# Idle TensorE products behind the steps of the first group's attention, and a new interleaving

### Which function is being tuned?

```python
qkv = x @ Wqkv + bqkv                                  # 12 heads of 16, windows of 128 tokens
q = jnp.max(q.reshape(b, HEADS, nw, 2, n1 // 2, HEAD_DIM), axis=3)
attn = jax.nn.softmax(jnp.einsum('bhwqd,bhwkd->bhwqk', q * scale, k), axis=-1)
o = jnp.einsum('bhwqk,bhwkd->bhwqd', attn, v)
return o.transpose(0, 2, 3, 1, 4).reshape(b, nw * nq, DIM_OUT) @ Wproj + bproj
```

### What was edited?

A helper issues n products of the constant tile `aw_h[:, 0:128]` with 512 of its columns into bank 3, for the first group alone, and six steps of attention call it after their own products. Nothing reads the result; bank 3 is first used by the middle thread. The `ORDER` strings of all four engines are new as well: they run the same steps of each thread, interleaved otherwise.

```diff
--- before.py
+++ after.py
@@ ORDER: new strings for POOL, ACT, PE and DVE; the start of PE's @@
-                'A3 W2 A59 M7 A M4 A M3 A2 M2 A2 M2 A M4 A M2 A M A5 M6 A2 M3 A2 M2 A M A3 M6 A M5 A8 M5 A3 M A3 M2 A6 M4 A '
+                'A3 W2 A58 M3 A M4 A M4 A M5 A M3 A2 M A M3 A4 M A M A5 M5 A M A M2 A M A M2 A M A3 M6 A M5 A8 M5 A3 M A2 M A M '
...
@@ -883,6 +883,11 @@
 
                 return (x_h[:, q, c0:c0 + n], x_l[:, q, c0:c0 + n], x_d[:, q, c0:c0 + n], x_m[:, c0:c0 + n])
 
+            def keep_clock(g, n):
+                if g == 0:
+                    for _ in range(n):
+                        mm(bank(3), aw_h[:, 0:P], aw_h[:, 0:512], start=True, stop=True)
+
             def queries_keys_a(g, b):
                 yield
                 wait(e, x_lo, g, 2 * b + 2)
@@ -906,6 +911,7 @@
                 for w in range(W):
                     last = split_mm(bank(0, P, C * w, C * w + C), raw_x(b, P * w, P), weights(2 * C, C))
                 last.then_inc(t_vps.sem, 1)
+                keep_clock(g, 4)
 
             def out_transposed(g, b):
                 yield
@@ -913,6 +919,7 @@
                 for w in range(W):
                     last = tr(bank(0, HP * D, P * w, P * w + P), t_o[:, HP * w:HP * w + HP, :].rearrange("p a b -> p (a b)"), ident[:, :])
                 last.then_inc(t_oT.sem, 1)
+                keep_clock(g, 2)
 
             def out_projected(g, b):
                 yield
@@ -920,6 +927,7 @@
                 for s in range(2):
                     last = mm(bank(0, P, 0, C), t_ot[:, s, :, :], tproj[:, s, :], start=s == 0, stop=s == 1)
                 last.then_inc(t_y.sem, 1)
+                keep_clock(g, 1)
 
             def scores_in_halves(g, b):
 
@@ -961,6 +970,7 @@
                 for k in range(4):
                     last = tr(bank(T_BANK[c], P, P * k, P * k + P), t_p[:, 4 * c + k, :], ident[:, :])
                 last.then_inc(t_pT.sem, 1)
+                keep_clock(g, c)
 
             def weighted_values(g, b):
```

More of the change, by code:

```diff
@@ L287, in tower @@
             'POOL': (
-                'A21 M3 A7 M A2 M A2 M3 A6 M4 S2 M A2 S5 A3 S4 A S5 A M A S3 M A2 S8 A S3 A2 S10 M3 S8 A3 S A S2 M2 S3 M3 '
-                'S2 A3 S4 A4 S10 A M A S5 M S13 A S A M2 S M S8 A2 S5 M2 S3 M3 S6 M S2 M S5 M S3 M2 S9 M2 S29'
+                'A21 M3 A7 M2 A4 M3 A6 M2 S2 M2 A2 M S3 A S A2 S3 A2 S8 M A S A S3 M S A S2 A S4 A2 S11 M3 S8 A2 S A S A S2 '
+                'M2 S3 M3 S2 A3 S5 A3 S2 A S3 A S M2 S A S18 A S3 A S M S2 M2 S6 A2 S5 M2 S3 M3 S10 M2 S3 M S3 M2 S9 M2 S29'
             ),
             'ACT': (
[6 rows of a table removed]
[6 rows of a table added]
             ),
             'PE': (
[8 rows of a table removed]
[8 rows of a table added]
             ),
             'DVE': (
[10 rows of a table removed]
[10 rows of a table added]
             ),
```

### What did one profiled run look like?

One profiled execution on the slowest core, in us unless ns is written; L12 is line 12 of the kernel. 1 busy time (PEld: TensorE's weight loads), 2 busy tenths in 40 slices (PEclk: granted clock), 3 DMA queues, 4 the chain that ended last, 5 costly groups with the idle time before them and its releaser, 6 DMA issues.

```text
span 781.8 us, 13022 instructions
## 1 busy us (share of the span) xinstructions
PE 674.6 (86%) x4642; PEld 464.8 (59%) x4642; DVE 572.5 (73%) x1158; ACT 397.6 (51%) x668; POOL 296.5 (38%) x388
## 2 busy tenths in 40 slices
PE   5777599879789999799599997898799989859984
PEld 3566468768446774478265775586358647725542
DVE  3676776763577869975798759976763897479994
ACT  2485385254576443536865523655862352475521
POOL 4133113120055684542345945522414341234432
PEclk9967689879799999999899989999999999989996
DMA  6152302000000000000000000000000000000000
GB/s 212 41 200 96 123 26 82 15 14 2 1 13 3 13 15 1 0 15 2 21 15 15 0 1 1 2 2 2 21 1 1 1 1 1 1 21 0 1 1 20
DMA packets 8943, 19.60 MB, mean 25 GB/s; under 512 B 2057, under 2 KB 4777, under 8 KB 8113
## 3 DMA queue, kind: packets, MB, share of 16 engines
q1 hardware_dynamic: 7152, 15.63, 5.7%
q10 hardware_dynamic: 1728, 3.15, 1.4%
HBM read 17.20 MB, written 1.57 MB: 24 GB/s over the span
## 4 chain that ended last, share of the span: by engine, by line
PE 59%; DVE 22%; issue 10%; ACT 5%; POOL 3%; DMA 1%; DVEq 0%; SPq 0%; POOLq 0%
PE ps L856 6%; PE ps L860 5%; PE ps L859 5%; PE ps L857 5%; PE ps L858 5%; DVE scan_arena L1642 5%; PE ps L1165 4%; DVE ps L1632 3%; PE ps L1117 3%; PE ps L1092 3%; PE ps L1079 3%; PE ps L1108 3%; PE ps L950 2%; PE ps L937 2%; PE ps L962 2%
## 5 line engine op out<-in xcount | busy, mean ns | idle before, releaser
L562 POOL TENSOR_TENSOR scan_arena<-scan_arena,s_x 128x512 f32<-128x512 f32 x96 | 121.8, 1269 | 122.3 <-ACT scan_arena L779 122.2
L1642 DVE TENSOR_TENSOR_SCAN scan_arena<-scan_arena,ps 128x512 f32<-128x512 f32 x96 | 116.9, 1218 | 2.7
L769 ACT ACTIVATE scan_arena<-s_dt,a_all 128x512 f32<-128x512 f32 x96 | 68.6, 718 | 91.2 <-DVE scan_arena L1642 90.8
L1632 DVE SCALAR_TENSOR_TENSOR ps<-ps,ra_all,scan_arena 128x512 f32<-128x512 f32 x96 | 72.3, 753 | 29.2 <-PE ps L860 17.5
L856 PE MATMUL ps<-x_h,sw_h 128*128 128x512 f16 x192 | 76.4, 398 | 19.0 <-DVE scan_arena L1642 11.3
L857 PE MATMUL ps<-x_l,sw_h 128*128 128x512 f16 x192 | 76.0, 396 | 0.0
L858 PE MATMUL ps<-x_h,sw_l 128*128 128x512 f16 x192 | 75.4, 393 | 0.0
L859 PE MATMUL ps<-x_d,sw_d 128*128 128x512 f16 x192 | 74.8, 390 | 0.0
L860 PE MATMUL ps<-x_e,sw_d 128*128 128x512 f16 x192 | 74.8, 390 | 0.0
L554 POOL TENSOR_TENSOR scan_arena<-scan_arena 128x512 f32<-128x512 f32 x44 | 55.9, 1270 | 49.6 <-DVE scan_arena L1650 49.5
L1650 DVE SCALAR_TENSOR_TENSOR scan_arena<-ps,scan_arena 128x512 f32<-128x512 f32 x96 | 65.9, 687 | 8.7 <-PE ps L860 6.9
(11 more groups left out here) (297 smaller groups left out, 1793.1 us busy)
## 6 DMA issues: line engine op xcount, KB each, us to landing
scan_arena<-in_w_scan_dram SPq DMA_DIRECT2D x5, 1280.0 KB
x_raw<-in_x_t_dram ACTq DMA_DIRECT2D x12, 256.0 KB, 2.7
scan_arena<-in_w_exp_dram SPq DMA_DIRECT2D x3, 768.0 KB
w<-in_w_dram SPq DMA_DIRECT2D x1, 1728.0 KB
out_dram<-scan_arena SPq DMA_DIRECT2D x8, 192.0 KB, 1.9
scan_arena<-in_w_att_dram SPq DMA_DIRECT2D x1, 1152.0 KB
scan_arena<-in_w_att_dram SPq DMA_DIRECT2D x1, 576.0 KB
s_dt<-in_x_t_dram SPq DMA_DIRECT2D x2, 256.0 KB, 5.9
```

What stands on the lines that cost most here:

```text
L562: tt(s_w[:, i % NW, :], s_w[:, i % NW, :], s_x[:, i // N1, :], ALU.mult).then_inc(s_wxs.sem, 1)
L769: act(s_a[:, i % NA_, :], s_dt[:, i // N1, :], ACT.Exp, scale=a_all[:, i:i + 1]).then_inc(s_as.sem, 1)
L1632: stt(out=scan_in(g, i), in0=o, scalar=ra_all[:, i:i + 1], in1=w, op0=ALU.mult, op1=ALU.mult).then_inc(s_bx.sem, 1)
L1642: e.tensor_tensor_scan(s_h[:, i % NH, :], s_a[:, i % NA_, :], scan_in(g, i), 0.0, ALU.mult, ALU.add).then_inc(s_hs.sem, 1)
```

### How fast was the old version?

| what | value |
| --- | --- |
| time, median of 3 runs | 783.69 us (780.88 to 784.09) |
| the profiled execution: time, span | 783.59 us, 781.8 us |
| TensorE busy | 674.6 us, 86% of the span, 4642 products |
| VectorE busy | 572.5 us, 73% |
| ScalarE busy | 397.6 us, 51% |
| GpSimd busy | 296.5 us, 38% |
| mean granted clock of TensorE | 0.921 |

### What did the forecast say?

From 30 to 100 us no single engine was taken to bound the kernel, but a chain through TensorE, VectorE and ScalarE, one block at a time. 783.7 - 3 (stretch) - 1 (new order) = 779.7 us, 8 in 10 between 773 and 788.

### Did it help?

Slower: a run takes 0.94% more time than it did.

| what | before | after |
| --- | --- | --- |
| time, median of 12 runs each | 782.05 us (777.54 to 784.09) | 788.52 us (784.59 to 793.88) |
| ratio after to before, 95% interval | | 1.0094 (1.007 to 1.0117) |
| the profiled execution: time, span | 783.59 us, 781.8 us | 784.59 us, 782.9 us |
| mean granted clock of the profiled execution | 0.921 | 0.932 |
| mean granted clock, median of several executions | 0.921 (23 executions) | 0.925 (12 executions) |

The kernel became slower by 6.5 us. The profiled execution of after is the fastest of its twelve, so its trace shows 1 us of the loss and not the usual 6.5 us; what follows compares stretches of traces, and medians.

A forecast was written before the change was run, and what follows sets the result against it.

The forecast's parts named there:

- The clock would rise in the first attention: 30 to 100 us, mean clock 0.70: at 2.4 GHz 7 us of the chain's TensorE lines goes away, 6 us expected.
- The stretch would end 3 us sooner: 30 to 100 us: 6 us won by the clock, less 3 us of 44 idle products (9.7 us) ahead of chain work.
- The gain would be kept to the end: Behind the stretch: the first group's middle steps start sooner and TensorE is nearly full from there, so 3 us stays.
- The new order was given -1 us, without a row: Every later stage, all four engines: -1 us from waits the new order may fit better, several us of spread either way.
- The strongest way to the other side: 30 to 100 us: clock mostly 1.2 GHz, products cost 19 us, a third on the chain, order adds waits; 790 us; slower 0.18.

### Why was the prediction wrong?

The change made the kernel 6.5 us slower (788.52 against 782.05 us, ratio 1.0094, 1.007 to 1.0117); 779.7 us had been predicted, with 773 to 788 us as the range.

**The main cause.** It is the new interleaving of the engines, not the products. With the new order alone the kernel took 791.9 us (ratio 1.0145, 1.0105 to 1.0185), with the products alone 780.7 us (ratio 0.9994, 0.9972 to 1.0017). Within the new order it is the part behind 374 us, the third and fourth group's middle steps: with the old order put back from 374 us on the kernel took 780.7 us, with the old order put back from 547 us on 784.7 us. This much is shown by the exchanged orders. The traces show two ways in which the time goes:

- From the end of the third group's attention to the end of its middle steps the four kernels with the new order there take 2.8 us more. With the new order up to 547 us the clock there is the 0.95 of the products alone, and TensorE has 21 products more ahead of the end (145.7 against 144.1 us busy): the last weighted values of the fourth group's attention. The stretch that they are taken from takes 16.7 us with them and without them, so nothing is saved.
- From the end of the fourth group's attention on the four kernels with the new order there take 3.7 us more, by the means. TensorE has the same 1134 products in it, and is longer busy because 38.1 to 44.0 us of it are at 1.2 GHz against 24.8 to 33.3 us with the old order. That the order brings this lower clock is the likely reading of four traces against four; no run shows it.

**The clock would rise in the first attention.** Right: the granted clock from 30 to 60, 60 to 80 and 80 to 100 us was 0.72, 0.74 and 0.62 before, 0.94, 1.00 and 0.91 with the products alone, and 0.89, 1.00 and 0.74 in the kernel after. This is what the Trainium skill describes in "TensorE: Matmul & The Clock Gate", Part 1: "the default state is throttled, and activity releases the throttle". The trace agrees, since idle products with no reader raised the granted clock there.

**The stretch would end 3 us sooner (6 us won by the clock, 3 us paid for idle products on the chain of waits).** About right for the products alone: the first attention ended at 87.5 us instead of 91.7 us, 4.2 us sooner, and the idle products stood on the chain for 1.7 us (2.9% of 58 us), so that the clock won about 5.9 us, an estimate from these two. In the kernel after it ended at 93.1 us, since its own order takes that back, at a high clock.

**The gain would be kept to the end.** Wrong. With the products alone the trace is 6.6 us ahead at the end of the last attention (545.6 against 552.2 us), then the clock is 0.93 and not 0.95 in the rest, TensorE is busy 3.3 us longer with the same products, and 3.4 us are left; by the medians it is 0.7 us. The prediction took the clock of the later stretches as given, and in these two traces it was not the same.

**The new order was given -1 us, without a row.** This is the step that failed, and by its size it decides the sign. Measured with the products in place, it costs 7.8 us (788.5 against 780.7 us), and 10.5 us without them (791.9 against 781.4 us). The prediction treated half of the diff as noise round a small gain, when it rewrote the order of every engine for the whole span, most of it far behind the stretch for which the products were costed.

**The strongest way to the other side was 790 us: the clock stays low in the first attention, the products cost 19 us, a third of it on the chain, and the order adds waits on TensorE.** That the time came near is luck: the clock was high there, and the products stood on the chain for 1.7 us. Only the last clause, an order that does not fit, was what happened. Of the middle stretch's loss 1.6 us are products put ahead and 1.0 us waits, in the kernel with the new order up to 547 us; the last stretch's loss goes with a low clock, but behind 548 us and not in the first attention.

**What stays open.** The medians of the parts do not add up: with the products in place the new order up to 374 us is worth 0.0 us and from 374 us on 4.7 us (785.5 against 780.7 us), the whole 7.8 us. A typical execution of the kernel after spends about 118 us at 1.2 GHz (twice one minus the clock, times the time), and 97 to 102 us with the products alone or with the new order on one side of 374 us only. Among its own twelve executions the slower ones have the lower clocks, 784.6 us at 0.934 and 793.9 us at 0.916. So the lower clock goes with the missing 3 us, but the one trace of the kernel after, its fastest execution, has 106 us at 1.2 GHz, and no trace shows where the others have more. Why the clock is lower with the new order, in the last stretch and in the whole, was not settled either. The mean clock alone does not set the time: with the new order from 374 us on the median clock is 0.937, as high as with the products alone (0.938), and the kernel is 4.7 us slower.

### What carries over to other kernels?

Price both halves of a diff: when a change comes with a new order of the engines, look on the engine that is full for steps taken ahead of the step that the next stage waits for, and ask whether the stage behind gets shorter by them. Where it does not, because it waits for something else, they cost their full length. Two orders can be cut where they have done equally many steps of each thread, and the exchanged halves find the costly stretch in a few runs. A time won early, by a higher clock or otherwise, is a forecast for the next mark only; check the clock behind it before carrying it to the end.

### What did the hardware show that was not expected?

- 44 products of 512 columns that nothing reads cost no more than they gave: the time with them is 0.9994 (0.9972 to 1.0017) of that without. They stood on the chain of waits for 1.7 us, and the stretch in which they stand ended 4.2 us sooner.
- Less time at 1.2 GHz is not time won. The kernel before has it for about 124 us of 782 us (twice one minus the median clock of 0.921, times the time), the kernel with the products alone for about 97 us, 27 us less, and the time fell by 0.7 us. A part of this is that the products themselves keep TensorE busy.
- A stretch with the same products and the same order took 229.6 us at a clock of 0.95 and 232.8 us at 0.93. Over eight traces of this stretch, with two orders, TensorE's busy time less half of what it has at 1.2 GHz is 189.6 to 190.7 us, while the busy time itself is 198.7 to 205.5 us.
